# Strassen's products from the second chunk on, and the experts' routing in two parts

### Which function is being tuned?

```python
rw = softmax(cond_8)                       # per sequence, over 8 experts
w, sel = top_k(rw, 2)
w = w / w.sum()
mlp = lambda x, g, u, d: (gelu_tanh(x @ g) * (x @ u)) @ d    # 256 -> 1024 -> 256
c = mlp(x, shared) + sum(w[e] * mlp(x, expert[sel[e]]) for e in (0, 1))
# then a router picks one of 8 FFNs by the last token of c; out = x + c + 0.3 * (FFN(c) @ Wo + bo)
```

### Which lines change?

`HEAD` becomes 1: only the two blocks of the first chunk go as plain tiles (four of them), and the second chunk goes as two more pairs. The head's tiles now carry the hi and lo pieces of chunk 1 in pair form (its weight sums and the sums of x) in place of those of chunks 1 and 2. The softmax of the experts and the maxima (`route`) run at the very beginning on VectorE, and the rest (`choose`: the indices, the normalisation, the gains) beside the second pair. The work beside later pairs is shifted by two pairs, so that it stands beside the same blocks.

```diff
-    HEAD = 2
+    HEAD = 1
...
 # ScalarE, beside(n)
-                k = n - 9
+                k = n - 11
                 if k in (0, 2, 4, 6):
                     x1_hi(k)
                     x1_hi(k + 1)
...
 # ScalarE, main
             for n, (i, t) in enumerate(HEAD_TILES):
                 tile_gelu(i, t)
-                if n < 3:
-                    hi(1, ("g", "u", "d")[n])
-                if n >= 4:
-                    xs_hi(n - 4)
-                    hi(2, ("g", "rs", "nr", "u1")[n - 4])
-                    if n == 7:
-                        hi(2, "d")
+                if n == 1:
+                    hi(1, "g")
                 h_round(0, 0, i, t)
+                if n == 1:
+                    xs_hi(0)
+                    hi(1, "rs")
+                if n == 2:
+                    xs_hi(1)
+                    hi(1, "nr")
+                    xs_hi(2)
+                    hi(1, "u1")
+                    xs_hi(3)
+                    hi(1, "d")
...
 # VectorE, beside(n)
-                k = n - 2
+                if n == 1:
+                    choose()
+                k = n - 4
...
 # VectorE, route()
                 for b in range(B):
                     ve.max(top[:, b, :], prob[:, b, :]).then_inc(route_dve, 1)
+
+            def choose():
                 ve.wait_ge(route_dve, 2 * B + 4)
                 for b in range(B):
                     ve.max_index(top_i[:, b, :], top[:, b, :], prob[:, b, :]).then_inc(route_dve, 1)
...
 # VectorE, main
             ve.memset(gain[:, :], 1.0).then_inc(route_dve, 1)
+            route()
 
             ve.wait_ge(w_loaded[0][0], 16)
...
-            ve.wait_ge(route_dve, B + 1)
             for n, (i, t) in enumerate(HEAD_TILES):
                 tile_product(i, t)
                 if n == 0:
                     x_sums(2)
                     x_sums(3)
-                elif n < 4:
-                    lo(1, ("g", "u", "d")[n - 1])
-                elif n == 4:
-                    w_sums(2, 0)
-                elif n == 5:
-                    w_sums(2, 1)
-                    w_sums(2, 2)
-                elif n == 6:
-                    lo(2, "rs")
-                elif n == 7:
-                    lo(2, "nr")
-                if n >= 4:
-                    xs_lo(n - 4)
+                elif n == 1:
+                    w_sums(1, 0)
+                elif n == 2:
+                    w_sums(1, 1)
+                    w_sums(1, 2)
+                    lo(1, "g")
+                    xs_lo(0)
+                    lo(1, "rs")
+                elif n == 3:
+                    xs_lo(1)
+                    lo(1, "nr")
                 h_rest(0, 0, i, t)
-                if n == 3:
-                    route()
-                elif n == 4:
-                    lo(2, "g")
-                elif n == 7:
-                    lo(2, "u1")
-                    lo(2, "d")
+            xs_lo(2)
+            xs_lo(3)
+            lo(1, "u1")
+            lo(1, "d")
```

### What did one profiled run look like?

One profiled execution on the slowest core, in us unless ns is written; L12 is line 12 of the kernel. 1 busy time (PEld: TensorE's weight loads), 2 busy tenths in 40 slices (PEclk: granted clock), 3 DMA queues, 4 the chain that ended last, 5 costly groups with the idle time before them and its releaser, 6 DMA issues.

```text
span 434.5 us, 6492 instructions
## 1 busy us (share of the span) xinstructions
PE 425.8 (98%) x2008; PEld 354.4 (82%) x2008; DVE 357.3 (82%) x613; ACT 297.2 (68%) x529; POOL 11.9 (3%) x22
## 2 busy tenths in 40 slices
PE   6999999999999999999999998999999999999996
PEld 4888888888888888887888877888888888889896
DVE  4877889899898999889798887989899884677963
ACT  5556687677878786777878878688787865574340
POOL 3700000000000000000000000000000000000000
PEclk8999999999999999999999999999999999999999
DMA  7610851212111121112021111521210000014202
GB/s 250 167 34 25 165 174 48 75 38 61 49 61 37 50 73 48 50 48 73 27 65 56 49 48 50 121 87 49 72 46 28 3 0 0 2 48 86 75 8 90
DMA packets 43345, 27.57 MB, mean 63 GB/s; under 512 B 19792, under 2 KB 42576, under 8 KB 43312
## 3 DMA queue, kind: packets, MB, share of 16 engines
q1 hardware_dynamic: 42656, 26.49, 21.5%
q0 software_dynamic: 512, 0.66, 0.6%
q10 hardware_dynamic: 144, 0.01, 0.0%
HBM read 25.05 MB, written 2.10 MB: 62 GB/s over the span
## 4 chain that ended last, share of the span: by engine, by line
PE 94%; ACT 1%; DMA 1%; issue 1%; DVE 1%; SPq 0%; ACTq 0%; DVEq 0%
PE turn L1054 62%; PE acc L1054 31%; DMA xo<-in_x_dram 1%; PE acc L1197 1%; ACT L509 1%; PE acc L1236 0%; DVE h L767 0%; ACT w_hi L431 0%; ACT turn L563 0%; DVE xo L1001 0%; SPq L324 0%; SPq L330 0%; ACT rexp L506 0%; PE acc L1154 0%; ACT nav L502 0%
## 5 line engine op out<-in xcount | busy, mean ns | idle before, releaser
L1054 PE MATMUL turn<-xT_hi,w_lo 128*128 128x512 f32 (+1 forms) x372 | 142.6, 383 | 1.7 <-ACT turn L563 1.7
L1054 PE MATMUL turn<-xT_lo,w_hi 128*128 128x512 f32 (+1 forms) x372 | 141.8, 381 | 0.0
L1054 PE MATMUL turn<-xT_hi,w_hi 128*128 128x512 f32 (+1 forms) x372 | 141.6, 381 | 0.0
L554 ACT ACTIVATE h_hi<-h 128x512 fp32r<-128x512 f32 x96 | 60.3, 628 | 45.8 <-DVE h L767 45.7
L1054 PEld LDWEIGHTS turn<-xT_hi,w_lo 128*128 128x128 f32 x372 | 70.2, 189 | 16.3 <-ACT turn L563 2.9
L1054 PEld LDWEIGHTS turn<-xT_hi,w_hi 128*128 128x128 f32 x372 | 70.1, 189 | 13.4
L777 DVE TENSOR_TENSOR h_lo<-h,h_hi 128x512 fp32r<-128x512 f32 x96 | 66.6, 694 | 17.5 <-ACT h_hi L554 15.6
L1054 PEld LDWEIGHTS turn<-xT_lo,w_hi 128*128 128x128 f32 x372 | 70.2, 189 | 12.9
L1054 PE MATMUL acc<-h_hi,w_lo 128*128 128x512 f32 x192 | 75.0, 391 | 0.0
L1054 PE MATMUL acc<-h_hi,w_hi 128*128 128x512 f32 x192 | 74.8, 390 | 0.0
L1054 PE MATMUL acc<-h_lo,w_hi 128*128 128x512 f32 x192 | 74.8, 389 | 0.0
(11 more groups left out here) (145 smaller groups left out, 458.9 us busy)
## 6 DMA issues: line engine op xcount, KB each, us to landing
w_raw<-n_L_cond_skill_gate_dram SPq DMA_DIRECT2D x16, 256.0 KB, 3.0
w_raw<-in_L_cond_skill_up_dram SPq DMA_DIRECT2D x16, 256.0 KB, 2.9
w_raw<-n_L_cond_skill_down_dram SPq DMA_DIRECT2D x16, 256.0 KB, 2.7
xo<-in_x_dram SPq DMA_DIRECT2D x4, 512.0 KB, 5.1
w_raw<-_L_cond_shared_gate_dram SPq DMA_DIRECT2D x8, 256.0 KB, 3.4
w_raw<-in_L_cond_shared_up_dram SPq DMA_DIRECT2D x8, 256.0 KB, 3.8
w_raw<-_L_cond_shared_down_dram SPq DMA_DIRECT2D x8, 256.0 KB, 3.0
out_dram<-xo SPq DMA_DIRECT2D x8, 256.0 KB, 2.1
```

Source lines behind the costliest of these rows:

```text
L554: sc.activation(h_hi[:, m % RING, :], h32[:, m % 2, :], ACT.Copy).then_inc(h_hi_done, 1)
L1054: ins = pe.matmul(o, l, r, start=start and i == 0, stop=stop and i == len(passes) - 1, skip_group_check=True)
```

### How long did it take before?

| | us |
|---|---|
| median of 3 runs | 436.54 |
| lowest, highest | 436.10, 437.64 |
| the profiled execution's own time | 436.26 |
| its span in the profile | 434.5 |
| TensorE (PE) busy | 425.8 (98%) |
| VectorE (DVE) busy | 357.3 (82%) |
| ScalarE (ACT) busy | 297.2 (68%) |

### What was predicted before the run?

TensorE was taken to bound the stretch that changes: 436.54 us, less 1.36 saved by two pairs, plus 0.8 of stalls at the first pair, gave 436.0 us. The range was 434.9 to 437.5 us.

### What happened to the run time?

Run time stayed within half a per cent, up by 0.25%.

The kernel became slightly slower: 437.33 us median of 22 runs (436.83 to 438.07), against 436.21 us for the kernel before in the same comparison (435.17 to 438.26). The ratio is 1.0025, with a 95% interval of 1.0017 to 1.0033. The profiled execution of the changed kernel took 437.28 us, with a span of 435.4 us (434.5 before).

A forecast was written before the change was run, and what follows sets the result against it.

The forecast's parts named there:

- TensorE bounds the stretch, and two blocks as pairs save 1.36 us: Early tiles and pairs: TensorE always busy; a block takes 8.16 us, a pair 7.48, so two pairs save 1.36 us.
- The first pair stalls some 0.6 us, with perhaps 0.2 at its up sum: First pair: seed copy and "nr" split ready near 25.2 us, TensorE wanting them near 24.6; VectorE enters late, perhaps 0.2 more.
- the term of 0.8 us in the sum: First pair's expected loss, added to the forecast time: some 0.6 us of stall plus perhaps 0.2 at the first up sum.
- TensorE's own time, 24.6 us: Start of the first pair: when TensorE would want the seed copy and the split of "nr".
- the experts' choice should just fit: Second pair: the choice of experts costs VectorE about 1.2 us, which should just fit.
- The softmax at the start costs nothing: Kernel start: the softmax lies before VectorE's cast at 6.41 us, which waited 1.72 us for a DMA; no cost.
- The strongest way to the other side: First two pairs: each crowded-chain operation waits for its partner on the other engine; some 2.8 us of stalls, 438.0 us.
- slower by over 0.3%: Whole kernel: the outcome class given chance 0.17, beside 0.56 for within 0.3% and 0.27 for faster by over 0.3%.

### Why was the prediction wrong?

The prediction was 436.0 us, about half a microsecond faster than the 436.54 us that it started from; the kernel took 437.33 us against 436.21, 0.25% slower (interval 0.17% to 0.33%). The time lies in the range given, but on the other side of the kernel before.

The main cause of the outcome: TensorE loses 2.00 us at the first two pairs, waiting for the crowded preparation, and saves 1.36 us by the two pairs, so the first pair that both kernels have comes 0.63 us later (its up sum, VectorE's addition that completes half of a pair's up product, starts at 44.78 instead of 44.15 us). A pause on VectorE that falls on the path of the tail adds 0.3 us. The profiles' spans differ by 0.9 us, the medians by 1.12.

- *TensorE bounds the stretch, and two blocks as pairs save 1.36 us.* Right. With both engines' order of work rearranged in the changed kernel, so that the first pair had no stall, the up sum came at 43.27 us, 0.88 before that of the kernel before, with 0.3 us still lost at the second pair; the time fell by 1.26 us to 436.07.
- *The first pair stalls some 0.6 us, with perhaps 0.2 at its up sum.* This is the step that failed, in its size: the term of 0.8 us in the sum measured 2.00, of which 1.47 at the first pair. The prediction had the last tile's gelu near 23 us and its product near 24, and they started at 23.22 and 23.89. But it then put ScalarE's copy that seeds TensorE's next sum, and VectorE's split of the weight sum "nr", near 25.2 us, and they ended at 25.78 and 25.83, with TensorE starting at 25.98: from the product's start there are still the product (0.75 us), and then a rounding and a copy on ScalarE, or two subtractions on VectorE, before TensorE may go on. It added some 0.6 us too little behind the last start that it had right; another 0.15 lies between the chain's end and TensorE's matmul, and 0.08 in the longer step behind that. TensorE's own time, 24.6 us, was right.
- *The cause of the stall is the order of the queue.* The prediction counted the operations ahead of the gelu, but did not ask whether the first pair needed them. With the gelu put ahead of four roundings on ScalarE, nothing else changed, the kernel took 436.44 us, 0.9 less. ScalarE took its operations in the order written, though the last matmul of the gelu's input had started at 20.97 us and lasted 0.39. The Trainium skill ("TensorE: Matmul & The Clock Gate", the table of specifications) says that ScalarE's and VectorE's queues are strict FIFOs; the trace agrees, with that gelu at 23.22 us in one order and at 21.34 in the other.
- *The second pair: the experts' choice should just fit.* The choice itself fits: it ends at 37.79 us on VectorE, and TensorE goes on at 38.92 us without a gap. But the pair lost 0.53 us. The prediction had the reason, VectorE entering the first pair late, and put 0.2 us on it at that pair's up sum; TensorE lost nothing there, but more at the start of the second pair. The first of the first pair's two products on VectorE started only at 32.05 us, ScalarE rounded it at 32.84, and the seed copy that stands behind ended at 33.96, where TensorE wanted it at 33.60. The other runs fit: with ScalarE's order alone changed, VectorE's first up sum still came 4.04 us behind TensorE's first wait and the second pair still lost 0.52 us; with VectorE's order alone changed, it came 3.76 us behind and the loss was 0.22.
- *The softmax at the start costs nothing.* Right. Put alone into the kernel before, it gave 436.19 us against 436.25; the cast behind it still waited 0.31 us for its DMA.
- *The strongest way to the other side, 2.8 us of stalls in the first two pairs and 438.0 us.* The place and the side were right, with 2.00 us of stalls; the reason only in part. Two waits of one engine for the other stand in the chain (VectorE 0.94 us for the gelu, ScalarE 0.87 us for the product), but ahead of them stand four roundings that waited for no other engine. The chance given to slower by over 0.3% was 0.17; the outcome, 0.25% slower, lies among the times within 0.3%, which had 0.56.

### What carries over to other kernels?

A change that takes work off the bounding engine also takes away the time in which the others prepared the next stage: write down, for each in-order engine, when the first unit of the new stage gets each of its inputs, and count from the end of the last operation, not from its start. Before adding engine time, sort the queue: an operation whose result is needed late, in front of one that is needed now, delays it by its full length (here four roundings put a gelu 1.9 us later, and that cost the kernel 0.9 us). And a wait that names one releaser may have a second one right behind it; moving the named one alone won nothing here (437.59 us), moving what both hang on won 0.9 us.

### What did the runs show of the hardware that was not expected?

VectorE shows pauses of 0.35 us that its dependences do not explain. All four kernels with `HEAD = 1` and no added operations have one near 404 us, between the two halves of the second sequence's bias: the second half starts 0.48 to 0.49 us behind the end of the first, where both kernels with `HEAD = 2` have 0.13. With 24 tiny operations added near the start of VectorE's program it vanished there in both kernels that got them, and a product near 267 us came late: 0.44 and 0.45 us behind the end of the gelu that it needs, instead of 0.09 and 0.10. There it cost as much. So a pause belongs to a place in the engine's stream of instructions, and an edit at the start moves it onto or off the path of a stage far behind.

The traces' DMA records point to what stands at that place. One queue carries packets of 8 KB that are marked as instructions (q14 in the profile's list of queues). One of them starts 0.67 us behind the end of the pause in the changed kernel (at 405.38 us), and 0.67 us behind the start of the late product with the added operations (at 268.61). With the added operations seven of these packets come 9.5 to 14.0 us earlier (405.38 becomes 394.55, and 278.12 becomes 268.61), while the others stay within 0.31 us. Between two of the seven the changed kernel's trace has 127 to 133 instructions of VectorE. So both pauses stand where VectorE's next instructions are fetched, about 128 at a time. That the fetch makes the pause is inferred from this; no run changes the fetch alone.

The Trainium skill ("Runtime: NRT & Kernel Launch", "Instruction fetch mechanics") says that instructions are fetched in blocks of 256 and that crossing a boundary costs one step of a DMA queue, mostly hidden. Here the packets that move with VectorE's instructions are half that size, and 0.35 us was not hidden.
